# Moving the normalised-input and input transposes, doubling a residual buffer, and moving the token-number add to VectorE, in a fused tokeniser, attention and routed-expert kernel

### What is the reference?

```python
h = einsum('btd,du->btu', windows(x), W) + b            # 5 taps of 128, 252 tokens
xn = layernorm(layernorm(h)) * gamma + beta             # outer norm, then the block's own
q, k, v = split(xn @ w_qkv)                             # 8 heads of 16, causal
a = softmax(q @ k.T * 16 ** -0.5) @ v
h = h + (a @ w_out + b_out + layernorm(h))
z = layernorm(h)
e = argmax(z @ Wr + br); gate = softmax(z @ Wr + br)[e]
out = h + gate * (relu(z @ W1[e] + b1[e]) @ W2[e] + b2[e])
```

### What does the change do?

- `z_transpose` goes from turn 6 to the end of turn 5, behind `c_transpose`, and writes bank MID instead of M1; the two waits on MID move from `project_qk` to it, its wait on `h_sb` goes, and so does the convolution's wait on `zT_sb`.
- ScalarE's `zT_copy` goes ahead of the exponential of head 6, behind `cT_copy`.
- `x_transpose` of sequence `i+2` goes ahead of `values(b, 0)` in turn 7. VectorE's `residual` goes ahead of the row maximum of head 6.
- `base_h` has two buffers, and ScalarE's `residual` waits for GpSimd's add of two sequences before instead of one.
- `record_id`, which adds 1008 to the token numbers of 126 x 2 records, moves from GpSimd to VectorE, and there has no wait of its own on the scatters.

```diff
-        base_h = sb("base_h", [128, 2, D])
+        base_h = sb("base_h", [128, 2, 2, D])
...
 # GpSimd
-                                base_h[0:HALF].rearrange("p c u -> p (c u)"),
+                                base_h[0:HALF, b.r % 2].rearrange("p c u -> p (c u)"),
...
-            def record_id(b):
-                wait(pool, id_sb, b.lag(4))
-                wait_dma(pool, scattered, b.lag(4), dmas=2)
-                wait_apart(pool)
-                ids = rec[0:HALF, b.r % 4, :, IDCOL].bitcast(I32)
-                g.tensor_scalar(ids, ids, float(4 * T), 0.0, ALU.add, ALU.add).then_inc(id_sb, 1)
...
-                    if hd == 6 and i.lag(6).live():
-                        record_id(i.lag(6))
...
 # ScalarE
-                       ps[:, M1, 0:T].rearrange("p (c k) -> p c k", c=2)).then_inc(zT_sb, 1)
+                       ps[:, MID, 0:T].rearrange("p (c k) -> p c k", c=2)).then_inc(zT_sb, 1)
...
-                wait(act, base_sb, b.lag(1))
+                wait(act, base_sb, b.lag(2))
                 for n in range(2):
-                    a.activation(base_h[0:HALF, n], h[0:HALF, c, n], ...
+                    a.activation(base_h[0:HALF, c, n], h[0:HALF, c, n], ...
...
-                    if hd == 6 and u.live():
-                        cT_copy(u)
+                    if hd == 6:
+                        if u.live():
+                            cT_copy(u)
+                        if i.live():
+                            zT_copy(i)
...
                     if hd == 6 and i.live():
-                        zT_copy(i)
                         residual(i)
...
 # VectorE
+            def record_id(b):
+                wait(dve, id_sb, b.lag(4))
+                ids = rec[0:HALF, b.r % 4, :, IDCOL].bitcast(I32)
+                v.tensor_scalar(ids, ids, float(4 * T), None, ALU.add).then_inc(id_sb, 1)
...
-                turn((tokens, t), (row_max, n, 5), (token_stats, t))
+                turn((tokens, t), (row_max, n, 5), (record_id, r), (token_stats, t))
                 tiles(5)
-                turn((token_moments, t), (row_max, n, 6), (logit_bias, r), (logit_max, r))
+                turn((token_moments, t), (residual, u), (row_max, n, 6), (logit_bias, r), (logit_max, r))
                 tiles(6)
-                turn((residual, u), (logit_diff, r), (row_max, n, 7), ...
+                turn((logit_diff, r), (row_max, n, 7), ...
...
 # TensorE
                     wait(pe, h_sb, b.lag(1))
-                    wait(pe, zT_sb, b.lag(2))
...
             def z_transpose(b):
                 wait(pe, z_sb, b, per=2)
-                wait(pe, h_sb, b.lag(-1))
+                wait(pe, cn_sb, b.lag(5))
+                wait(pe, qk_sb, b.lag(1), per=2)
                 for n in range(2):
-                    last = tp(ps[:, M1, ...
+                    last = tp(ps[:, MID, ...
...
             def project_qk(b):
                 wait(pe, zT_sb, b)
-                wait(pe, cn_sb, b.lag(5))
-                wait(pe, qk_sb, b.lag(1), per=2)
...
-                    if hd == 5 and u.live():
-                        c_transpose(u)
-                    if hd == 6:
+                    if hd == 5:
+                        if u.live():
+                            c_transpose(u)
                         if i.live():
                             z_transpose(i)
+                    if hd == 6:
                         if u.live():
                             project_out(u)
                         if i.live():
                             project_qk(i)
                     if hd == 7:
+                        if i.lag(-2).live():
+                            x_transpose(i.lag(-2))
                         if b.live():
                             values(b, 0)
-                        if i.lag(-2).live():
-                            x_transpose(i.lag(-2))
```

More of the change, by code:

```diff
@@ L693, in residual @@
                 wait(act, pool_sc, b)
-                wait(act, base_sb, b.lag(1))
+                wait(act, base_sb, b.lag(2))
                 for n in range(2):
-                    a.activation(base_h[0:HALF, n], h[0:HALF, c, n], ACT.Identity, bias=neg_mr[0:HALF, n:n + 1],
+                    a.activation(base_h[0:HALF, c, n], h[0:HALF, c, n], ACT.Identity, bias=neg_mr[0:HALF, n:n + 1],
                                  scale=one_r[0:HALF, n:n + 1]).then_inc(base_part, 1)
@@ L1180, in step @@
                 tiles(4)
-                turn((tokens, t), (row_max, n, 5), (token_stats, t))
+                turn((tokens, t), (row_max, n, 5), (record_id, r), (token_stats, t))
                 tiles(5)
-                turn((token_moments, t), (row_max, n, 6), (logit_bias, r), (logit_max, r))
+                turn((token_moments, t), (residual, u), (row_max, n, 6), (logit_bias, r), (logit_max, r))
                 tiles(6)
-                turn((residual, u), (logit_diff, r), (row_max, n, 7), (hits, r), (residual_stats, u), (first_hit, r),
+                turn((logit_diff, r), (row_max, n, 7), (hits, r), (residual_stats, u), (first_hit, r),
                      (second_max, n), (residual_moments, u), (one_expert, r), (max_part1, n), (max_part2, n), (first_rest, i))
@@ L1260, in z_transpose @@
                 wait(pe, z_sb, b, per=2)
-                wait(pe, h_sb, b.lag(-1))
+                wait(pe, cn_sb, b.lag(5))
+                wait(pe, qk_sb, b.lag(1), per=2)
                 for n in range(2):
-                    last = tp(ps[:, M1, n * HALF:(n + 1) * HALF], z[0:HALF, b.r % 2, n, :], ident[0:HALF, 0:HALF])
+                    last = tp(ps[:, MID, n * HALF:(n + 1) * HALF], z[0:HALF, b.r % 2, n, :], ident[0:HALF, 0:HALF])
                 last.then_inc(zT_ps, 1)
```

### Where does the old version spend its time?

The page is one execution under the profiler, slowest core; times in us unless marked ns, Lnnn a source line. Parts: engine busy times, 40 slices in busy tenths (PEclk is TensorE's granted clock), DMA queues, the critical chain, the costliest instruction groups (busy, mean ns, idle before and its releaser), DMA issues.

```text
span 541.2 us, 16608 instructions
## 1 busy us (share of the span) xinstructions
PE 451.5 (83%) x4217; PEld 378.9 (70%) x4217; DVE 403.3 (75%) x1396; ACT 339.0 (63%) x894; POOL 404.8 (75%) x800
## 2 busy tenths in 40 slices
PE   3668899999899999999999999998759866676650
PEld 3456688888787888888888888886547655565430
DVE  6448887978888798888989898897773657466760
ACT  1331777778787877878777888778545632445430
POOL 5330467788888889988999898999745777677774
PEclk9697999999999999999999999999985975679995
DMA  3043554464444445444455444544315134855520
GB/s 88 19 127 110 147 161 140 137 171 135 138 123 137 117 142 155 135 126 135 126 145 146 135 132 126 140 135 132 109 41 152 52 88 133 215 153 148 151 69 16
DMA packets 63364, 67.48 MB, mean 125 GB/s; under 512 B 35139, under 2 KB 54351, under 8 KB 63314
## 3 DMA queue, kind: packets, MB, share of 16 engines
q1 hardware_dynamic: 56402, 53.92, 36.5%
q0 software_dynamic: 6336, 12.47, 7.1%
q10 hardware_dynamic: 576, 0.53, 0.3%
HBM read 40.46 MB, written 26.48 MB: 124 GB/s over the span
## 4 chain that ended last, share of the span: by engine, by line
PE 53%; DVE 11%; DMA 9%; issue 8%; SPq 8%; DVEq 4%; ACT 4%; POOL 3%; POOLq 0%; ACTq 0%
PE ps L1245 8%; SPq L431 6%; DMA K<-splits 6%; PE ps L1273 5%; PE ps L1325 4%; PE ps L1312 4%; PE ps L1431 3%; PE ps L1300 3%; PE ps L1298 3%; DVEq L345 3%; PE ps L1296 3%; PE ps L1442 2%; PE ps L1280 2%; DVE expert L1084 2%; PE ps L1364 2%
## 5 line engine op out<-in xcount | busy, mean ns | idle before, releaser
L857 DVE TENSOR_REDUCE nmax<-ps 126x3 f32<-126x378 f32 x256 | 135.7, 545 | 23.5 <-PE ps L1300 22.3
L627 ACT ACTIVATE P<-ps 126x378 f32<-126x378 f32 x256 | 123.3, 483 | 42.8 <-PE ps L1314 41.9
L518 POOL TENSOR_SCALAR_AFFINE_SELECT P<-P 126x252 f32<-126x252 f32 x256 | 105.9, 424 | 43.5 <-ACT P L627 39.9
L584 POOL DMA_INDIRECT out_dram<-y,tile_in x70 | 70.7, 1010 | 23.6 <-issue 18.9
L576 POOL DMA_INDIRECT bins<-rec,slot x64 | 67.0, 1047 | 16.5 <-issue 11.7
L1312 PE MATMUL ps<-Q,K 99*126 99x252 bf16 x256 | 72.9, 285 | 0.0
L1300 PE MATMUL ps<-causal,ident_bf 126*126 126x252 bf16 x256 | 71.3, 279 | 0.0
L1298 PE MATMUL ps<-K,Q 96*126 96x252 bf16 x256 | 71.1, 278 | 0.0
L1296 PE MATMUL ps<-K,Q 96*126 96x126 bf16 x256 | 59.4, 232 | 11.2 <-DMA K<-splits 8.4
L1431 PE MATMUL ps<-tT,expert 128*128 128x128 f32 x140 | 38.2, 362 | 28.0 <-DVE expert L1084 24.3
L1314 PE MATMUL ps<-Q,K 99*126 99x126 bf16 x256 | 56.3, 220 | 0.0
(11 more groups left out here) (174 smaller groups left out, 1254.8 us busy)
## 6 DMA issues: line engine op xcount, KB each, us to landing
splits<-parts SPq DMA_DIRECT2D x96, 126.0 KB, 2.4
Q<-splits SPq DMA_DIRECT2D x96, 126.0 KB
K<-splits SPq DMA_DIRECT2D x96, 126.0 KB
tile_in<-bins SPq DMA_DIRECT2D x70, 129.0 KB, 2.3
xt<-in_x_dram SPq DMA_DIRECT2D x32, 128.0 KB, 2.8
out_dram<-y,tile_in POOLq DMA_INDIRECT x70, 2.4
experts<-in_L_ffn_W_dram SPq DMA_DIRECT2D x2, 512.0 KB
bins<-rec,slot POOLq DMA_INDIRECT x64
```

The lines of the kernel that those rows point to most:

```text
L518: g.affine_select(out=diag, in_=diag, compare_op=ALU.is_ge, fill=0.0, base=0, pattern=[[0, 2], [1, HALF]], channel_multiplier=-1).then_inc ...
L584: g.indirect_dma_start(out.rearrange("b t u -> (b t) u"), bass.IndirectOffsetOnAxis(ap=tile_in[:, t % RING, IDCOL:REC].bitcast(I32), axis= ...
L627: a.activation(P[0:HALF, hd, :], ps[0:HALF, TRN + hd % 2, 0:TRI], ACT.Exp).then_inc(exp_sb, 1)
L857: v.tensor_reduce(nmax[0:HALF, b.r % 2, :, 0, hd], ps[0:HALF, NAT + hd % 2, 0:TRI].rearrange("p (c s) -> p c s", c=3), AX.X, ALU.max, nega ...
```

### How fast was the old version?

| | before |
|---|---|
| median of three runs | 543.8 us |
| profiled execution's own time | 543.46 us |
| its span in the profile | 541.2 us |
| TensorE matmuls busy, whole span | 451.5 us (83%) |
| VectorE / ScalarE / GpSimd busy, whole span | 403.3 / 339.0 / 404.8 us |
| stretch 200 to 216 us: TensorE / VectorE / ScalarE / GpSimd busy | 15.93 / 13.46 / 11.65 / 14.53 us |
| stretch 280 to 296 us: the same | 15.80 / 14.58 / 11.67 / 14.55 us |
| granted TensorE clock in both stretches | 1.00 |

### What was predicted before the run?

TensorE was taken to set the pace. Removing its Q-projection stall gives 7.0 us at most, about 1.5 lost to other waits, little more from transfers: 543.8 - 5.6 = 538.2 us, range 534.3 to 542.3 us.

### What happened to the run time?

Slower: a run takes 3.0% more time than it did.

The change made the kernel slower: 560.94 us median (557.69 to 563.87, four runs) against 544.12 us before (543.8 to 546.21, four runs), a ratio of 1.0299 with a 95% interval of 1.0224 to 1.0375. The profiled execution took 558.66 us, with a span of 555.7 us.

The account below looks back on a forecast made before the run.

Parts of the forecast that it names:

- The price of the add: On VectorE, the token numbers were to cost about 0.2 us a step and free GpSimd.
- Neither limits: In the steady pipeline, the token numbers' cost on VectorE, about 0.2 us a step, and GpSimd's relief were not to matter.
- The stall at the Q projection: TensorE's Q weight load waits for ScalarE's zT copy; z transposed a turn earlier removes 0.24 us a step, 7.0 at most.
- The second residual buffer: Removes ScalarE's 15.3 us wait for GpSimd; Q and K copied some 0.4 us earlier, easing 6.9 us of K-transfer waits.
- The x transposes ahead of P times V: In TensorE's order, putting them ahead of P times V was to change nothing measurable.
- The way to the other side that was named: VectorE's residual waits for the output projection, delaying row maxima and TensorE: 0.3 us in 32 steps, near 547; slower 0.10.

### Why the prediction missed

The main cause of the measured slowdown is the move of the token-number add from GpSimd to VectorE. There one 126x2 add stands still for 1.33 us, until GpSimd is through a scatter, a select and a bias add, where it takes 0.16 us undisturbed. With that add put back on GpSimd and all the rest of the change kept, the kernel took 539.52 us against 542.0 us of the kernel before on the same chip; with that add moved alone, and nothing else changed, it took 556.43 us. With all of the change kept and the add on VectorE written as two adds of one column each, the kernel took 541.7 us.

- **The price of the add.** The prediction put it at about 0.2 us a step on VectorE. That step failed. It named no row for the figure, and the figure leaves out what GpSimd does at that place. It is about right for the add undisturbed, 0.16 us late in the kernel; in 22 steps in a row the add took 1.33 us.
- **"Neither limits".** The prediction took only TensorE's own order to be worth anything and said that neither VectorE nor GpSimd limits. This failed with the price. VectorE had some slack: it waited 18.8 us for TensorE in its row maxima between 80 and 430 us. But this was spread unevenly, and between 160 and 360 us it was only 5.8 us in 9 waits, 0.3 us a step. A hold of over 1 us a step is more than that. Then VectorE is late with the residual and its moments, GpSimd is late with the factors made from them (31.3 us of waiting, 4.4 us before), and VectorE can't go on before GpSimd's next factors are there. Read off the timelines, this is a loop of two engines that now sets the step. In the changed kernel GpSimd's power, which makes the factors that VectorE normalises with, ends at 216.93 us, the add at 221.02, VectorE's moments at 224.71, and the next power at 229.74 us: 12.81 us round, with 1.33 us of it in the add; the round behind it took 11.98 us.
- **How it sums up.** Against the same kernel with two adds of one column the step is 0.88 us longer (12.30 against 11.42 us). Over the 22 steps that were held this makes 19.4 us; the medians, 560.94 and 541.7 us, lie 19.2 us apart, though from different sittings.
- **The stall at the Q projection.** The prediction counted 0.24 us in each of 29 steps, 7.0 us at most, less 1.5 us lost again. The mechanism was right: with the add back on GpSimd, the time from the output projection to the Q projection fell from 0.64 to 0.44 us, and the wait of the weight load was gone from the steady steps. The size was too high: that kernel gained 0.57% (0.13 to 1.00%), about 3 us. The kernel with two adds of one column on VectorE has the same moves and the same 0.44 us, and no gain was measured for it (ratio to the kernel before 1.0015, 0.9981 to 1.0050), so the gain lies at the edge of what these runs can tell. With the add back on GpSimd, a step became 0.12 us shorter (11.54 to 11.42 us), half of the 0.24 us that was to be taken out. Part of the rest is seen again at the matmuls that rank the tokens of an expert, which came to wait for VectorE's row maxima (1.0 us between 160 and 360 us, with 1.1 us for their weights, none before), and at P times V, which came to wait for GpSimd's selects (1.0 us, and 2.6 us for its weights).
- **The second residual buffer.** It took away ScalarE's wait for GpSimd, 15.3 us, as predicted, and ScalarE waited 15.0 us for the Q and K projection instead. It didn't ease the wait for K's transfers, as had been hoped: 6.9 us before, 6.7 us with the add back on GpSimd.
- **The x transposes ahead of P times V.** The prediction expected nothing measurable of them. In the changed kernel TensorE waited there, 13.2 us between 160 and 360 us, but put back behind P times V they left the kernel at 558.76 us. They showed the late engine; they didn't make it late.
- **The way to the other side that was named.** The prediction feared that the residual, now ahead of a row maximum, would make VectorE late at 0.3 us a step. VectorE did become late, but not by this: the same order without the hold is no slower than the kernel before. The wait itself did come, at a small size: with the add back on GpSimd, VectorE's residual waited 7.8 us for the output projection between 80 and 430 us, and 2.5 us before, but only 0.6 us of this lies between 160 and 360 us.

### What carries over to other kernels?

Before moving a small operation from GpSimd to VectorE, look in both timelines at what GpSimd is doing at the new place, in every stage; where two engines run on from one instruction they can meet at the same place in step after step, as in the 22 here, so that a collision is paid each time. Compare an instruction's duration with that of its like: this add waited inside its busy time, with 0.0 us of idle time before it and no row among the waits, and only its mean of 1174 ns for two elements a partition, against 545 ns for a reduction of 378, gave it away. The largest new wait of the engine that sets the pace names the late engine, not the cause; put back what seems to cause it before believing it.

### What did the runs show of the hardware?

- A VectorE tensor-scalar over 126x2 elements in SBUF was held 1.33 us beside GpSimd, and two over 126x1 at the same point took 0.20 us together. The two elements lay a record apart. Which other VectorE instructions are held in this way wasn't tried.
- The hold outlasted the GpSimd instruction that was running when the add started. It began at 219.69 us in a scatter that ended at 219.85 us, and it ended at 221.02 us, just behind the second instruction after the scatter (220.98 us), though both of these started after the add. The Trainium skill, "SBUF — State Buffer", section "Who interferes with whom", gives the hold as one whole instruction; here the measured hold ran through a select and a bias add as well.
- Not every moment of a scatter holds. In the changed kernel an add 0.26 us into a scatter took 0.16 us, one 0.61 us into it 0.17 us, and one 0.40 us into a longer scatter (1.25 us) 0.38 us; those that came 0.74 us into it or later took 1.32 to 1.52 us.
